# First query block scored and shifted among the expert units, weighed beside the second block's scores; gate work moved to other steps

### What does this kernel compute?

```python
xn = layernorm(x)                                   # x: 4096 rows of 256
q, k, v = xn @ Wq.T + bq, xn @ Wk.T + bk, xn @ Wv.T + bv
qk = q @ k.T                                        # 4096 x 4096
theta = 0.5 + 0.2 * sigmoid(qk) + 0.15 * tanh(qk) + 0.1 * relu(qk)
s = softmax(theta) @ v @ Wo.T + bo
gates = softmax(xn @ gate_w.T + gate_b)             # 8 experts, the best 2 of each row
y = sum(top_gate[n] * (expert_w[top_idx[n]] @ xn + expert_b[top_idx[n]]) for n in (0, 1))
out = x + s * silu(y)
```

### What does the change do?

Score 7, the last chunk of the first block, moves among the units (now 8, 8 and 23 of them after scores 5, 6 and 7). The first block's maximum is folded and transposed there, POOL subtracts it from the eight ring buffers and ACT takes their Exp, also there. The second block's queries get a place of their own and are loaded once the last unit's transposes are done. The first block is weighed three quarters of a chunk a step from step 9 to step 19; from step 20 on the order is `weigh(s - 12)` as in the kernel before. The half tanh goes straight into the ring buffer, without `th`; the unit table is computed ahead of the first maximum. The gate arithmetic uses the gathered rows' own place instead of PSUM, and behind the last score (s >= 128) its four parts stand one step apart and behind the other work of their step. The top row values of the last block are transposed in step 129 instead of 128.

```diff
@@ -52,8 +52,8 @@
 PV_LAG = 12
 PBUF = 2
 VW = D + 2
-EARLY = 7
-UNITS = (0, 0, 0, 0, 0, 20, 19)
...
+        with ExitStack() as shared:
+            ew0 = sb("ew0", [P, E * D], F32, shared, "right")
+        with ExitStack() as shared:
+            xr = sb("xr", [P, XBUF, UT, D], F32, shared, "right")
+            y_sb0 = sb("y_sb0", [P, UT, D], F32, shared, "right")
+        xq.append((sb("xq_hi1", [P, KD, GW], F32R, ctx, "right"), sb("xq_lo1", [P, KD, GW], F32R, ctx, "right")))
+        sb("behind_queries", [P, E * D - 2 * KD * GW], F32, ffn, "right")
...
-            th = sb("th", [P, KPC, GW], F32, att)
             zmax = sb("zmax", [P, KPC, GW], F32, att)
             ring = [sb(f"ring{n}", [P, KPC, GW], F32, att) for n in range(EARLY)]
+            row_max = sb("row_max", [P, 2, 1], F32, att)
...
+            FOLD_N, ROWS_N, MAX_N, TOP_N, SHIFT_N = 4, 5, 6, 7, 8
+            EXP_N = {12: 0, 14: 1, 15: 2, 16: 3, 17: 4, 19: 5, 20: 6, 21: 7}
+            zfold0, top_z0 = zmax[:, 0], zmax[:, 1:2]
+            ps_zt, ps_top = ps_s[:, 0, 0], ps_s[:, 0, 2]
...
             def tanh_half(act, s):
                 act.wait_ge(scores, s + 1)
-                after(act, a_done, s)
-                nc.scalar.activation(th[:], chunk_ps(s), ACT.Tanh, scale=0.5).then_inc(th_done, 1)
+                nc.scalar.activation(ring[s % RING][:], chunk_ps(s), ACT.Tanh, scale=0.5).then_inc(th_done, 1)
...
-                    after(pe, b_done, {2: 0, 3: 1, 4: 2, 5: 3, 6: 4}.get(s, 0))
+                    after(pe, b_done, {2: 0, 3: 1, 4: 2, 5: 3, 6: 4, 7: 6}.get(s, 0))
                     score(s)
-                    for u in units(s):
+                    for n, u in enumerate(units(s)):
+                        if s == EARLY - 1 and n == ROWS_N:
+                            pe.wait_ge(folded, 1)
+                            pe.wait_ge(b_done, EARLY - 1)
+                            for q in range(GT):
+                                mm = nc.tensor.transpose(ps_zt[:, q * P:(q + 1) * P], zfold0[:, q * P:(q + 1) * P], ident[:])
+                            mm.then_inc(zt_ready, 1)
+                        if s == EARLY - 1 and n == TOP_N:
+                            pe.wait_ge(max_done, 1)
+                            for q in range(GT):
+                                mm = nc.tensor.transpose(ps_top[:, q * P:(q + 1) * P], row_max[:, q].broadcast_to([P, P]), ident[:])
+                            mm.then_inc(top_ready, 1)
...
+                    act.wait_ge(scattered[batch_of(KPC * s + KPC - 1)], 16 * 2 * GT * BATCHES[batch_of(KPC * s + KPC - 1)])
+                    if s == 1:
+                        act.wait_ge(table_ready, 1)
...
                         if n == 0:
+                            if s == EARLY - 1:
+                                act.wait_ge(rows_listed, 1)
                             tanh_half(act, s)
                         if n == 2:
                             tanh_full(act, s)
+                        if s == EARLY - 1 and n == SHIFT_N:
+                            act.wait_ge(top_ready, 1)
+                            nc.scalar.copy(top_z0[:, 0], ps_top).then_inc(top_done, 1)
+                        if s == EARLY - 1 and n in EXP_N:
+                            act.wait_ge(d_done, EXP_N[n] + 1)
+                            er = ring[EXP_N[n]]
+                            nc.scalar.activation(er[:], er[:], ACT.Exp, scale=0.1).then_inc(exp_done, 1)
...
+                rows_gone(batch_of(2 * KPC - 1))
+                unit_table()
 
                 for s in range(EARLY):
-                    if 3 <= s:
-                        rows_gone(min(s - 3, 2))
+                    rows_gone(batch_of(KPC * s + KPC - 1))
                     if s < UNITS_FROM:
                         running_max(dve, s)
                         add_relu(s)
                     if 1 <= s <= UNITS_FROM:
                         theta(dve, s - 1)
-                    if s == TABLE_STEP:
-                        rows_gone(0)
-                        unit_table()
                     for n, u in enumerate(units(s)):
...
+                        if s == EARLY - 1 and n == FOLD_N:
+                            dve.wait_ge(c_done, EARLY)
+                            nc.vector.tensor_tensor(zmax[:, 0:2], zmax[:, 0:2], zmax[:, 2:4], ALU.max).then_inc(fold_step, 1)
+                            dve.wait_ge(fold_step, 1)
+                            nc.vector.tensor_tensor(zfold0, zfold0, zmax[:, 1], ALU.max).then_inc(folded, 1)
+                        if s == EARLY - 1 and n == MAX_N:
+                            dve.wait_ge(zt_ready, 1)
+                            nc.vector.tensor_reduce(row_max[:], ps_zt.rearrange("p (q n) -> p q n", q=GT), AX.X, ALU.max
+                                                    ).then_inc(max_done, 1)
+
+            @block.gpsimd
+            def _(pool):
+                pool.wait_ge(top_done, 1)
+                for d in range(CPB):
+                    pool.wait_ge(b_done, d + 1)
+                    nc.gpsimd.tensor_tensor(ring[d][:], ring[d][:], top_z0.broadcast_to([P, KPC, GW]), ALU.subtract
+                                            ).then_inc(d_done, 1)
...
+                WEIGH_FROM, PER_STEP = EARLY + 1, 3
+
+                def weigh_parts(s):
+                    if s >= CPB + PV_LAG:
+                        return [(s - PV_LAG, range(KPC))]
+                    first = (s - WEIGH_FROM) * PER_STEP
+                    return [(n // KPC, [n % KPC]) for n in range(max(first, 0), min(first + PER_STEP, CPB * KPC)) if first >= 0]
+
+                def cast_step(e):
+                    return e + EXP_LAG if e >= CPB else WEIGH_FROM + e * KPC // PER_STEP - 1
+
+                def casts(s):
+                    return [e for e in range(NS) if cast_step(e) == s]
+
+
                 def gather_step(j, q, n):
                     return CPB * j + PV_LAG + GT * q + n
 
                 def scale_step(j, q):
                     return CPB * j + PV_LAG + 3 + q
+
+
+                def tanh_step(j, q):
+                    return scale_step(j, q) + (1 if scale_step(j, q) + 1 < NS else 2)
+
+                def gate_step(j, q):
+                    return scale_step(j, q) + (1 if scale_step(j, q) + 1 < NS else 3)
+
+                def tiles_at(step, s):
+                    return [(j, q) for j in range(NB) for q in range(GT) if step(j, q) == s]
+
+                def mix_step(j, q):
+                    return scale_step(j, q) + 1
...
+                    sp.wait_ge(t_ready, NU)
+                    load_queries(sp, 1)
                     for par in range(2):
                         sp.wait_ge(y_stored[par], 16 * ((NU + 1 - par) // 2))
                     sp.wait_ge(y_out, NU)
-                    load_queries(sp, 1)
...
                             if c == 0:
-                                if j == 1:
-                                    pe.wait_ge(y_out, NU)
-                                    busy(ps_o[:, 0, 0:P], 16)
                                 pe.wait_ge(xq_loaded[j % 2], 32 * (j // 2 + 1))
                             pe.wait_ge(b_done, s - 1)
                             score(s)
-                        if c == 0 and j < NB:
+                        if c == 0 and 1 < j < NB:
                             maxima(j)
-                        if s >= PV_LAG:
-                            weigh(s - PV_LAG)
+                        for w, tiles in weigh_parts(s):
+                            weigh(w, tiles)
                         if s == NS:
                             maxima(j)
-                        if c == 0 and j <= NB:
+                        if c == 0 and 1 < j < NB or s == NS + 1:
                             pe.wait_ge(max_done, j)
                             after(pe, top_done, j - 1)
                             for q in range(GT):
@@ -1068,8 +1146,7 @@
                     def weigh_first(j, q):
                         i = GT * j + q
                         act.wait_ge(yg_loaded[q], 32 * (j + 1))
-                        after(act, g_done, i)
-                        nc.scalar.activation(ps_w[:, 0], yg[:, q, 0], ACT.Identity, scale=weight[:, i, 0:1]).then_inc(y1_done, 1)
+                        nc.scalar.activation(yg[:, q, 0], yg[:, q, 0], ACT.Identity, scale=weight[:, i, 0:1]).then_inc(y1_done, 1)
 
                     def shift_rows(j):
                         act.wait_ge(top_ready, j)
@@ -1078,46 +1155,50 @@
 
                     def gate_tanh(i):
                         act.wait_ge(mix_done, i + 1)
-                        nc.scalar.activation(ps_w[:, 1], yg[:, i % GT, 1], ACT.Tanh).then_inc(tanh_done, 1)
+                        nc.scalar.activation(yg[:, i % GT, 0], yg[:, i % GT, 1], ACT.Tanh).then_inc(tanh_done, 1)
 
                     for s in range(EARLY, NS + PV_LAG):
-                        j, c, e = s // CPB, s % CPB, s - EXP_LAG
+                        j, c = s // CPB, s % CPB
                         if s < NS:
```

(112 more changed lines are left out.)

22 lines of the change are left out of this document (7 added, 15 removed).

### What did one profiled run look like?

One profiled execution on the slowest core, in us unless ns is written; L12 is line 12 of the kernel. 1 busy time (PEld: TensorE's weight loads), 2 busy tenths in 40 slices (PEclk: granted clock), 3 DMA queues, 4 the chain that ended last, 5 costly groups with the idle time before them and its releaser, 6 DMA issues.

```text
span 970.5 us, 18978 instructions
## 1 busy us (share of the span) xinstructions
PE 923.4 (95%) x7556; PEld 910.6 (94%) x7556; DVE 670.5 (69%) x866; ACT 627.8 (65%) x777; POOL 714.3 (74%) x430
## 2 busy tenths in 40 slices
PE   5898979998899999999999999999999999999977
PEld 5888878988899999999999999999999999999977
DVE  7668664425777777777777777776767776767775
ACT  2664335544776767777767767677767676777654
POOL 2776720001899989989898989898989898999831
PEclk9899999999999999999999999999999999999999
DMA  9876447673011110101010101010101011110101
GB/s 309 274 249 205 153 138 246 213 235 109 11 34 34 33 52 16 61 6 61 13 54 23 50 22 45 23 45 28 39 28 39 31 36 34 34 34 12 39 17 44
DMA packets 53864, 75.94 MB, mean 78 GB/s; under 512 B 6034, under 2 KB 35219, under 8 KB 53395
## 3 DMA queue, kind: packets, MB, share of 16 engines
q1 hardware_dynamic: 41728, 47.72, 16.0%
q0 software_dynamic: 6144, 16.79, 5.5%
q10 hardware_dynamic: 5906, 10.24, 2.8%
HBM read 39.60 MB, written 35.13 MB: 77 GB/s over the span
## 4 chain that ended last, share of the span: by engine, by line
PE 78%; DVE 6%; ACT 6%; DMA 6%; issue 3%; POOL 1%; ACTq 0%; SPq 0%; DVEq 0%
PE ps_s L726 36%; PE ps_o L1028 12%; PE ps_o L1029 11%; PE ps_o L1030 11%; DMA expert_out_scratch<-y_sb 4%; PE ps_y L794 1%; PE ps_v L455 1%; ACT y_sb L828 1%; DMA x_all<-in_x 1%; ACT x_all L204 1%; DVE ring L748 1%; PE ps_v L442 1%; DVE p_lo L1157 1%; PE ps_x L195 1%; ACT th L733 1%
## 5 line engine op out<-in xcount | busy, mean ns | idle before, releaser
L1209 POOL TENSOR_TENSOR ring<-ring,top_z 128x1024 f32<-128x1024 f32 x120 | 289.6, 2414 | 110.0 <-ACT top_z L1077 109.0
L1215 POOL TENSOR_TENSOR p_lo<-ring,p_hi 128x1024 fp32r<-128x1024 f32 x118 | 285.0, 2415 | 53.2 <-ACT p_hi L1101 53.2
L726 PE MATMUL ps_s<-xq_hi,k_hi 128*128 128x256 f32 x1008 | 287.3, 285 | 10.6 <-DVE ring L753 8.8
L726 PE MATMUL ps_s<-xq_lo,k_hi 128*128 128x256 f32 x1008 | 285.6, 283 | 0.0
L726 PE MATMUL ps_s<-xq_hi,k_lo 128*128 128x256 f32 x1008 | 285.5, 283 | 0.0
L1028 PE MATMUL ps_o<-vals,p_hi 128*128 128x258 f32 x960 | 273.6, 285 | 3.0 <-DVE p_lo L1157 3.0
L1029 PE MATMUL ps_o<-vals,p_hi 128*128 128x256 f32 x960 | 271.5, 283 | 0.0
L1030 PE MATMUL ps_o<-vals,p_lo 128*128 128x258 f32 x960 | 271.1, 282 | 0.0
L753 DVE SCALAR_TENSOR_TENSOR ring<-ps_s,ring 128x1024 f32<-128x1024 f32 x126 | 153.8, 1221 | 124.5 <-ACT ps_s L737 124.5
L726 PEld LDWEIGHTS ps_s<-xq_hi,k_hi 128*128 128x128 f32 x1008 | 193.1, 192 | 12.0 <-DVE ring L753 9.8
L1101 ACT CAST p_hi<-ring 128x1024 fp32r<-128x1024 f32 x128 | 134.5, 1051 | 107.0 <-PE ps_o L1030 104.0
(11 more groups left out here) (212 smaller groups left out, 1163.1 us busy)
## 6 DMA issues: line engine op xcount, KB each, us to landing
xr<-expert_rows_scratch SPq DMA_DIRECT2D x39, 256.0 KB, 3.4
expert_out_scratch<-y_sb ACTq DMA_DIRECT2D x39, 256.0 KB, 3.3
xn_t_scratch<-k_hi SPq DMA_DIRECT2D x16, 256.0 KB, 2.9
xn_t_scratch<-k_lo SPq DMA_DIRECT2D x16, 256.0 KB, 3.7
xq_hi<-xn_t_scratch SPq DMA_DIRECT2D x16, 256.0 KB, 2.6
xq_lo<-xn_t_scratch SPq DMA_DIRECT2D x16, 256.0 KB, 2.9
x_in<-in_x SPq DMA_DIRECT2D x32, 128.0 KB, 2.0
out_y<-x_in SPq DMA_DIRECT2D x32, 128.0 KB, 1.9
```

The costliest lines, as they stand in the source:

```text
L726: mm = nc.tensor.matmul(chunk_ps(s)[:, kt, :], left, right, start=n == 0, stop=n == 3 * KD - 1)
L1209: nc.gpsimd.tensor_tensor(ring[d % RING][:], ring[d % RING][:], top_z[:, d // CPB % 2].broadcast_to([P, KPC, GW]), ALU.subtract).then_inc( ...
L1215: nc.gpsimd.tensor_tensor(p_lo[:, e % PBUF], ring[e % RING][:], p_hi[:, e % PBUF].bitcast(F32), ALU.subtract).then_inc(p_lo_done, 1)
```

### How fast was the old version?

| what | before |
|---|---|
| median of three runs (lowest, highest) | 974.2 us (970.92, 980.51) |
| profiled execution: time / span | 972.68 us / 970.5 us |
| PE, DVE, ACT, POOL busy share | 95%, 69%, 65%, 74% |
| span of 24 score matmuls in the steady steps, in the chain of waits | 2.87 to 2.88 us |
| theta addition on DVE (L753), mean | 1.22 us |
| low part on POOL (L1215), mean | 2.42 us |
| expert units, first transposes to last store | 134.6 to 226.8 us |
| PE busy from 235 to 250 us | 10.30 of 15 us |
| PE busy in the 400 us from 500 to 900 us | 400.00 us |

### What did the forecast say?

TensorE was taken to bound the steady steps, leaving only units with load, way into the second block and tail to change: 0.5 + 5.8 + 4 = 10.3 us off 974.2, so 964 us, range 957 to 972.

### Faster or slower?

New time over old: 1.0301, so slower.

The change made the kernel slower by 3%: 1002.47 us median (1000.83 to 1008.34, 4 runs) against 973.73 us (970.92 to 980.51, 4 runs), a ratio of 1.0301 with a 95% interval of 1.0253 to 1.0348. The profiled execution took 1003.36 us, its span is 1001.6 us.

A forecast was written before the change was run, and what follows sets the result against it.

The forecast's parts named there:

- the strongest way to the other side: Eight Exp delay evictions fully (8.4 us), score 7 and cold clock cost 9 us, tail gains nothing: about 979 us.
- the expert units with the query load: Expert units up to score 8: added costs against score 7 moved and the early query load, near 0.5 us gained.
- the way into the second block: Steps from score 8 to step 20: first-block weighing fills them, 5 to 6 us sooner; 5.8 us in the sum.
- the tail: Behind the last score: gate parts between low parts, in three steps, cost less behind the step's work, about 4 us.
- score 7 among the units: In the units' chain of stores into two buffers: score 7 delays the evictions, charged 3 us.
- eight Exps there: Among the units: eight Exp of 1.05 us crowd ACT, which evicts and issues the stores, charged 2.5 us.
- a colder clock: At the units: TensorE is colder as the first scores end sooner, charged 1 us.
- 6.9 us back: Before score 8: 2.9 us that score 7 took behind the units, and about 4 us from the early load.
- the first low part: On the way into the second block: it must follow score 8, 1.6 us left for it.

### Why was the prediction wrong?

The prediction was 964 us, with a range of 957 to 972; the kernel took 1002.5 us, also beyond the 979 us that the prediction named as the strongest way to the other side. Its sum held three parts, the expert units with the query load, the way into the second block, and the tail. The step that failed is its first sentence, that TensorE bounds the steady steps and only those three places can change. The change also moved an operand of 64 small DVE instructions, most of them in the steady steps, and the prediction gave that no term. They are the 32 mixes (a row tile's two gathered expert rows are added with their weights) and the 32 gates (the mixed row is multiplied by 1 plus its tanh). The steady steps alone brought 37.8 us.

**The main cause: gates that read two inputs from SBUF.** The changed kernel writes the tanh of the gate over a gathered row in SBUF and not to PSUM. The gate then reads both inputs from SBUF, and DVE holds it until the string of POOL instructions that runs beside it has ended. It took 2.66 us on average against 0.41 us before: in each steady block one gate took 5.7 us and the other 0.41 us. DVE's busy time rose from 670.5 to 744.9 us. These kernels part the cause from the rest (a steady block is the mean of 13):

| kernel | time, us | steady block, us | longest gate / mix in it, us |
|---|---|---|---|
| before | 973.7 | 46.40 | 0.43 / 0.48 |
| changed | 1002.5 | 49.31 | 5.74 / 1.01 |
| before, with gate and mix reading both inputs from SBUF, nothing else | 1011.7 | 49.33 | 5.76 / 0.92 |
| changed, the gate's tanh back in PSUM | 966.3 | 46.43 | 0.41 / 3.48 |
| changed, no gate or mix with two SBUF inputs in the steady steps | 964.4 | 46.42 | 0.43 / 0.48 |
| changed, gates behind theta, all inputs in SBUF | 973.2 | 46.98 | 3.48 / 1.03 |

**Why a held DVE instruction costs TensorE time, in a kernel whose DVE was busy 69%.** DVE works its list in order, and theta, the last addition of a step, stands behind the gate; the score two steps later waits for theta. In the changed kernel the gate ends at 528.23, theta at 529.36, and TensorE, which ran dry 1.9 us earlier, starts its score at 529.41. From 300 to 900 us these are the waits of the changed kernel that the kernel before does not have (engine line, released by: us in total, times, longest us; L1158 is the gate's tanh, L1196 the mix, L741 the score, L769 theta):

```profile
ACT yg L1158 <- DVE yg L1196: 54.7, 24, 4.3
...
PEld ps_s L741 <- DVE ring L769: 25.9, 12, 2.4
PE ps_s L741 <- DVE ring L769: 23.4, 12, 2.2
```

The hold spreads: ACT waits in its own list for the mix behind the gate, so it casts late, and POOL stands idle for up to 4.4 us for that cast. A hold of 3 us in the mix, which stands behind a theta, was made up for; one of 5.3 us in the gate, ahead of a theta, was not. With the gates behind theta the hold was 3.0 us and the kernel took 973.2 us, so most of the loss was gone; length and place of the hold changed together there.

**A second part of the loss is the clock.** Of the 13 steady blocks of the changed kernel seven took 48.6 us, 2.2 us more than before, and six took 50.1 us. TensorE's wait for theta is 1.9 to 2.2 us in both kinds. Two neighbouring blocks, and 3 us of the second of them (columns as in the rows of a stretch above, the granted clock third from the end):

```profile
516.12:564.70 48.58, 46.66 (x391) 46.45 (x390) 39.06 (x36) 33.54 (x38) 41.97 (x21) 1.00 0.11 34
564.70:614.76 50.06, 48.19 (x391) 47.97 (x390) 39.11 (x36) 33.47 (x38) 41.91 (x21) 0.97 0.11 32
```

```profile
580.00:583.00 3.00, 3.00 (x16) 3.00 (x16) 2.12 (x3) 2.35 (x3) 2.14 (x1) 0.52 0.00 0
```

In the longer kind TensorE waits from 575.8 to 577.96, runs on at full rate, and from 579.7 to 582.9 its matmuls start every 0.21 us instead of every 0.12 us: the lower of its two clock levels (1.2 and not 2.4 GHz), which it enters 1.5 us after the wait. That is 1.5 us in each of six blocks, 9 us of the 37.8; the 2.2 us of waiting in each of 13 blocks are the other 29. Why the same wait is followed by the lower clock in some blocks only is open. In the steady blocks of the kernel before and of the two with the gate's tanh in PSUM, TensorE has no wait and the clock stays at 1.00.

**The trace of the kernel before had the warning.** Behind the last score, DVE makes ten low parts (what the cast to the high part leaves over) from two SBUF inputs, and the first of them still meets a working POOL. DVE's row, and POOL's row beside it:

```profile
927.83 2.05 DVE L1157 TENSOR_TENSOR p_lo<-ring,p_hi 128x1024 fp32r<-128x1024 f32 x1 [2.30 <-ACT p_hi L1101]
```

```profile
926.38 2.40 POOL L1209 TENSOR_TENSOR ring<-ring,top_z 128x1024 f32<-128x1024 f32 x1
```

It took 2.05 us where the median of the ten is 1.225 us: POOL's instruction ended at 928.78, 0.95 us after the low part began, and the low part ended 1.1 us behind that. The chain of waits showed it as one long low part, and it was read as nothing else.

**The other terms**, by the changed kernel with no gate or mix that reads two SBUF inputs in the steady steps (profiled span 963.9 us, 6.6 us less than before; the fold ends a block's running maximum):

| term | forecast | measured |
|---|---|---|
| units and query load: start of score 8 | -0.5 | +2.0 (232.20 against 230.18) |
| way into the second block: score 8 to the fold of block 2 | -5.8 | -3.2 (85.04 against 88.22) |
| 13 steady blocks | 0 | +0.2 |
| tail: last fold to the end | -4 | -5.6 (43.25 against 48.89) |

- The units. The forecast charged 6.5 us for score 7 among the units (3), eight Exps there (2.5) and a colder clock (1), and counted 6.9 us back. In the changed kernel the last eviction of a unit's result came 8.85 us later, 233.00 against 224.15. By the evictions, 0.5 us was lost at the first unit (charged 1, for the clock), another 3.65 us by the twentieth (187.86 against 183.71), where both kernels have passed the score they share and the changed one score 7 too (charged 3). The next unit, ahead of which TensorE waits 1.04 us for the fold of the block's maximum and transposes it, brought 2.5 us more (its eviction at 191.90 against 185.23), and this had no term. The last 18 units, with the Exps, added 2.2 us (charged 2.5). In the kernel of the table, whose units are those of the changed one, the first eviction came 0.9 us ahead of that of the kernel before and the last 8.7 us behind, so a term of 0.5 us is less than two executions differ by. Taking score 7 out from behind the units and the earlier load gave back 6.65 us (score 8 had begun 6.03 us behind the last eviction, and now begins 0.62 us ahead of it).
- The way in. The forecast was that the first block's weighing fills the steps behind score 8, a gain of 5 to 6 us beside 1.6 us for the first low part. The steps of 5.0 us and the wait of 1.6 us came so, but the gain was over-sized. TensorE's gaps in this stretch had been only 5.2 us (83.00 us busy of 88.22), and 2.7 us remain in the changed one (82.33 of 85.04).
- The tail. The forecast was 4 us for gate parts taken out of the chain. TensorE's gaps behind the last fold fell by 3.6 us (from 48.89 - 37.54 to 43.25 - 35.49), near that size, though that the gate parts alone did it was not tried. The other 2.0 us are the clock, which had no term: TensorE was busy 35.49 us against 37.54 us with the same 288 matmuls, at a granted clock of 0.99 against 0.96 of full speed.

The three parts, rightly sized, would have given about 967 us (974.2 less 3.2 and 5.6, plus 2.0). The gain of the rest of the change was there, some 8 us (964.4 against 972.7 us beside it), and the place of the gates' operand cost more than four times as much.

### What carries over to other kernels?

When a change moves an operand between PSUM and SBUF, list for each VectorE instruction that reads it how many SBUF inputs it has afterwards, and what GpSimd does at that time. A two-input SBUF instruction of 0.4 us beside a GpSimd that works without a break is to be priced at the rest of GpSimd's string, not at 0.4 us. If it must be there, put it behind the instruction that releases the bottleneck engine. And a busy share says little of how much delay an engine can bear: here DVE made up for 3 us in a block where the held instruction stood behind theta, but not for 5 us where it stood ahead. A gap on TensorE can also cost more than its length, as the lower clock behind it took 1.5 us more in six of 13 blocks.

### What did the runs show of the hardware?

- A held DVE instruction does not get its turn between two POOL instructions that follow each other. It waited through three in the changed kernel (the last ending at 527.94, the gate at 528.23), through two with the gate's tanh back in PSUM, where the mix is held (516.50, 516.80), and through two with the gates behind theta (517.46 + 2.37 = 519.83, 520.12). The Trainium skill, in "SBUF — State Buffer", section "SBUF: two separate sides", states that of a DVE instruction with two SBUF inputs and a GpSimd instruction that reads SBUF whichever starts first has the shared ports for its whole instruction and the other one blocks. The trace agrees that the held one waits for the running one, but the wait is longer than that one instruction, and the measurement decides.
- POOL's instructions beside these three holds took their usual 2.37 to 2.41 us.
- DVE instructions with one input in SBUF and one in PSUM ran beside POOL at their usual time throughout: 1.22 us for theta, 0.41 us for the gate.
- After a wait of TensorE of 1.9 to 2.2 us the granted clock stayed at 1.00 in seven steady blocks of the changed kernel and fell in six (mean of the block 0.97, and 0.52 in the 3 us from 580 us, with matmuls 0.21 us apart instead of 0.12).
